# A two-stage kernel on eight cores: the norm, scaling and gate of each token tile moved into the attention stream, and the expert weight loads with it

## The chip, the cores and the metric

The kernel runs on all 8 cores of one Trainium2 chip. Each core works on its own sequence of 2048 tokens, with no traffic between cores. The metric is the device time of the slowest core, in microseconds, from several runs of the kernel.

## What is computed

For each sequence x of 2048 tokens by 1024 values, with 16 heads and chunks of 512 tokens (a chunk sees itself and the chunk before it):

```python
x1 = x + layernorm(attention(layernorm(x)) @ w_out)
xn = layernorm(x1)
t  = xn * rsqrt(mean(xn * xn) + 1e-5) * norm_scale
logits = t @ gate_w + gate_b                # 8 experts
top_v, top_i = top_k(logits, 2); w = softmax(top_v)
moe = sum over the 2 experts of w * (swiglu(t @ w1 + b1) @ w2 + b2)
y  = x1 + layernorm(xn + moe)
```

The inner width of an expert is 2048.

## The kernel before

The program has two blocks, one after the other. In each, every engine runs its own list of instructions, and semaphores join them.

**Attention.** One list, ORDER (`schedule`, line 48), sets the order of the work on all engines. Each entry has a time in slots, and every engine walks through the same sorted list and does its own part of each entry. A slot g is one pair of heads of one chunk (8 slots a chunk, 4 chunks). In slot g stand the score maxima of pair g ("q"), the exponentials and products of pair g-2 ("k", "av", 16 units, 8 in the first chunk), the projections of the next pair ("qp", "kp", "v"), and in four slots of each chunk (p = 3 to 6) the output projection of a 128-token tile of the chunk before ("o", two halves of 512 columns). The last chunk's four tiles are done behind the last slot. After "o" comes `residual` (line 138): statistics of the output (L409 to L414 on VectorE), the reciprocal root by Ln and Exp on ScalarE (L436, L438), the scaling (L420) and the add to x (L423), and the store of x1. The output halves pass through PSUM bank psP1, which the v projection uses too, and ScalarE copies them to the one buffer tmpa (L465) when the add of the tile before is done. "xr" loads the residual rows to xre (two buffers), "xl" the input of a later chunk to xln. SyncE issues these loads and stores (L259, L274, L280) and the small copies of shift rows (L267). Meanwhile Pool has queued casts of all expert weights from f32 to bf16 in DRAM, which the DMA engines carry out during attention.

**Between the stages.** The second block waits for the x1 stores, reads all of x1 back as xres (L729), takes the statistics of 16 tiles (L1010, L1011) and then, tile by tile: VectorE multiplies by the norm scale (qb, L1033), ScalarE writes t2 in bf16 (L952) and xn (L959), which SyncE stores (L734, L736), TensorE transposes qb in f32 (L844) and multiplies it with the gate (L879, `pe_gate`). Then VectorE works out the top two experts of each token and the lists of tokens per block of 128 rows (L1043 to L1216), in which each expert has whole blocks; 39 blocks are run in any case.

**Experts.** Each block has 4 units. A unit is an up projection of 1024 columns (L911), the swiglu on VectorE and ScalarE, transposes (L921) and a down projection (L932) two units later. The up weights of units 0 and 1 are in wupa (two transfers), those of units 2 and 3 in wupc, the down weights in wdn (two transfers). Pool fetches them by indirect DMA from a table of rows (L758); where a block has the expert of the block before, the index lies out of bounds and nothing is moved. The wupc part is fetched ahead from the f32 weights to a second half of wupc ("stage") and copied home by VectorE (`dve_home`, L1269). At which block of an expert the two stages for the next one are asked for is set in line 1203.

Pool's first loads stand in `pool_moe`: wupc and wupa when x1 is stored (L778, L782), wdn, b1 and b2 behind the last gate (L788 to L791), then the gather of the tokens (L762).

Of the kernel before, what the change touches and what calls it, by code (L numbers as in the profile page):

```python
# [15 lines left out]
C = S // W  # L16
# [34 lines left out]
def schedule():  # L51
# [31 lines left out]
    for g in range(C * KC + 2):  # L83
# [8 lines left out]
        if g > 1:  # L92
            nu = units(g - 2)
            for n in range(nu):
# [3 lines left out]
                if n % (nu // 2) == nu // 2 - 1:  # L98
                    add(t + 0.2, "rec", g - 2, 2 * n // nu)
                    add(t + 0.24, "ao", g - 2, 2 * n // nu)  # L100
        if last:
            continue
# [4 lines left out]
        if outs:  # L107
            kinds.append(("o", c - 1, p - 3, 0))
# [6 lines left out]
        if outs:  # L115
            kinds.append(("o", c - 1, p - 3, 1))
# [7 lines left out]
        for i, kind in enumerate(kinds):  # L124
            group(g + t0 + i * w, g + t0 + (i + 1) * w, *kind)
# [12 lines left out]
def residual(add, t, c, j):  # L138
    add(t - 0.3, "xr", c, j)
# [3 lines left out]
    add(t + 1.6, "x1s", c, j)  # L143
# [5 lines left out]
def build_nc():  # L149
# [42 lines left out]
    icol = sb("icol", [128, 1], F32)  # L192
    mark = sb("mark", [128, 8], F32)
# [10 lines left out]
    o_mm, oe_ok, ovar, oinv, x1_ok = sem("o_mm"), sem("oe_ok"), sem("ovar"), sem("oinv"), sem("x1_ok")  # L204

# [38 lines left out]
    srow = [sA(f"srow{i}", [16, 128], BF16) for i in range(2)]  # L244

# [5 lines left out]
    def sp_attn(e):  # L251
        e.dma_start(out=gwt[:, :], in_=gw_d[:, :]).then_inc(par_in, 16)
        e.dma_start(out=gbt[:, :], in_=gb_d[:, :]).then_inc(par_in, 16)
        for what, *a in ORDER:
# [14 lines left out]
            elif what == "xr":  # L269
                c, j = a  # L270
                tt = 4 * c + j
                if tt >= 2:
                    e.wait_ge(x1_st[j % 2], 16 * (tt // 2))
                e.dma_start(out=xre[:, (j % 2) * D:(j % 2 + 1) * D],  # L274
                            in_=x_d[tt * 128:(tt + 1) * 128, :]).then_inc(xr_in[j % 2], 16)
            elif what == "x1s":
# [4 lines left out]
                            in_=xre[:, (j % 2) * D:(j % 2 + 1) * D]).then_inc(x1_st[j % 2], 16)  # L281

# [38 lines left out]
    def dve_attn(e):  # L321
# [17 lines left out]
        for what, *a in ORDER:  # L339
# [64 lines left out]
            elif what == "ostat":  # L404
# [4 lines left out]
                e.bn_stats(ost[:, 0:6], tmpa[:, 0:512])  # L409
                e.bn_stats(ost[:, 6:12], tmpa[:, 512:1024])  # L410
# [4 lines left out]
            elif what == "oadd":  # L415
# [4 lines left out]
                e.tensor_scalar(tmpa[:, :], tmpa[:, :], ost[:, 12:13], ost[:, 15:16], OP.subtract, OP.mult)  # L420
                e.wait_ge(xr_in[j % 2], 16 * (tt // 2 + 1))
                e.drain()
                e.tensor_tensor(x, x, tmpa[:, :], OP.add).then_inc(x1_ok, 1)  # L423

    def act_attn(e):
        for what, *a in ORDER:
# [32 lines left out]
            elif what == "oevict":  # L459
# [26 lines left out]
    def pe_attn(e):  # L486
        e.wait_ge(const_ok, 1)
        last = {}
        for what, *a in ORDER:
# [38 lines left out]
            elif what == "o":  # L528
                c, j, h, dk = a
                tt = 4 * c + j  # L530
                if dk == 0:
# [6 lines left out]
                    last[1] = (oe_ok, 2 * tt + h + 1)  # L538
# [4 lines left out]
                if dk == KC - 1:  # L543
                    mm.then_inc(o_mm, 1)
            elif what == "q":
# [100 lines left out]
    xres = at("xres", [128, NT * D], F32, spare)  # L646
# [691 lines left out]
```

## Time and profile before

| | us |
|---|---|
| median of 3 runs | 2099.02 (2092.96 to 2167.85) |
| the profiled execution | 2101.08 |
| span of its slowest core, 4 | 2099.1 |
| TensorE busy | 1585.7 (76%) |
| VectorE busy | 1198.3 (57%) |
| ScalarE busy | 722.3 (34%) |

Times in the profile are microseconds from the span's start. Busy time is the sum over an engine's instructions; a matmul's end is modelled, so that a busy TensorE isn't one at its peak. The granted clock is a share of 2.4 GHz; 0.50 is 1.2 GHz. A row of the timeline has start, duration, engine, line, operation, output and inputs, and in brackets the idle time ahead of it with what ended it.

### The profile page before, as it was taken

The page shows a single profiled execution, that of the slowest core. Times are in us where ns is not written, and L with a number is a line of the kernel's source. Part 1 is how long each engine was busy: PE and PEld are TensorE (multiplying, and loading weights), DVE is VectorE, ACT ScalarE, POOL GpSimd, SP SyncE. Part 2 cuts the span into 40 slices and gives each one's busy share as a digit, 9 for nine tenths or more (in the row PEclk, how much of TensorE's full clock was granted, in tenths as well). Part 3 has the DMA queues.
Part 4 walks back from the last instruction along what each step waited for, and adds up shares of the span by engine and source line. Part 5 has one row for each costly group of instructions (what it writes and reads, how often), then busy time and mean ns, then how long its engine had stood idle before and what let it go on. Part 6 is the DMA issues. An engine that isn't in the chain of part 4 may idle for free.

```text
span 2099.1 us, 28099 instructions; the slowest of 8 cores (2048.8 to 2099.1 us)
## 1 busy us (share of the span) xinstructions
PE 1585.7 (76%) x8168; PEld 746.3 (36%) x8168; DVE 1198.3 (57%) x1721; ACT 722.3 (34%) x1295; POOL 578.8 (28%) x481
## 2 busy tenths in 40 slices
PE   0677688888888876049498979897985999999930
PEld 0223233333323322049243434343442444444410
DVE  6355566546655652243665747464753667667647
ACT  0144355555555545035032313221321232233223
POOL 3000000000000000000145645454553555655525
PEclk9899999999999988555599989898998999999975
DMA  9999999999999901853558776878699544552385
GB/s 166 122 130 115 110 142 145 122 124 136 143 117 122 129 31 61 221 210 153 193 102 280 122 269 149 244 144 248 112 261 271 140 65 85 174 145 32 56 263 216
DMA packets 100496, 318.53 MB, mean 152 GB/s; under 512 B 40768, under 2 KB 46912, under 8 KB 92416
## 3 DMA queue, kind: packets, MB, share of 16 engines
q0 software_dynamic: 78352, 244.73, 64.0%
q1 hardware_dynamic: 22000, 72.01, 10.6%
q8 instruction: 75, 1.23, 0.3%
q14 instruction: 69, 0.57, 0.1%
HBM read 960.27 MB, written 116.92 MB: 513 GB/s over the span
## 4 chain that ended last, share of the span: by engine, by line
PE 53%; DMA 14%; DVE 13%; issue 7%; DVEq 6%; POOL 3%; ACT 2%; another core or an unknown queue 1%; ACTq 1%; POOLq 0%; SPq 0%
PE psU L911 18%; PE psY L932 9%; DMA wupa<-wub,dni 8%; DVE mxv L379 6%; PE psP L511 4%; PE psS L559 3%; PE psT L581 2%; PE psV L879 2%; DMA wdn<-wdb,dni 2%; PE psO L600 2%; PE psS L560 2%; PE psS L562 2%; DVEq L1252 2%; PE psP L523 2%; PE psP L540 1%
## 5 line engine op out<-in xcount | busy, mean ns | idle before, releaser
L911 PE MATMUL psU<-wupa,xfm 128*128 128x512 bf16 x1248 | 299.8, 396 | 80.4 <-DMA wupa<-wub,dni 79.1
L379 DVE TENSOR_REDUCE mxv<-psS 128x1 f32<-128x768 f32 (+7 forms) x256 | 228.1, 891 | 196.0 <-PE psS L562 194.7
L474 ACT ACTIVATE attnT<-psT 128x512 bf16<-128x512 f32 x448 | 221.9, 507 | 297.8 <-PE psT L584 129.7
L932 PE MATMUL psY<-wdn,hf 128*128 128x512 bf16 x1248 | 296.8, 381 | 10.2 <-DMA wdn<-wdb,dni 8.2
L969 ACT ACTIVATE gt<-gt 128x512 f32<-128x512 f32 x156 | 98.3, 630 | 583.5 <-DVE gt L1225 574.4
L911 PE MATMUL psU<-wupc,xfm 128*128 128x512 bf16 x1248 | 282.1, 379 | 0.0
L1225 DVE TENSOR_TENSOR gt<-psU,b1bc 128x512 f32<-128x512 f32 x156 | 107.7, 690 | 297.3 <-PE psU L911 277.4
L511 PE MATMUL psP<-t1fm,wqk 128*128 128x512 bf16 x512 | 184.4, 400 | 26.9 <-DVE kaug L373 22.4
L911 PEld LDWEIGHTS psU<-wupa,xfm 128*128 128x128 bf16 x1248 | 122.9, 101 | 224.9 <-issue 105.8
L1269 DVE COPY wupc<-wupc 128x8192 bf16 x76 | 174.6, 2297 | 48.5 <-issue 26.8
L778 POOL DMA_DIRECT2D wupc<-wuc x2 | 1.5, 772 | 703.1 <-DMA x<-xre 703.1
L932 PEld LDWEIGHTS psY<-wdn,hf 128*128 128x128 bf16 x1248 | 121.9, 98 | 159.5 <-issue 14.8
L758 POOL DMA_INDIRECT wdn<-wdb,dni x76 | 143.9, 1894 | 100.6 <-PE psY L932 80.1
L581 PE MATMUL psT<-qaug,kaug 128*128 128x512 bf16 x448 | 155.5, 348 | 17.4 <-ACT attnT L474 16.5
L911 PEld LDWEIGHTS psU<-wupc,xfm 128*128 128x128 bf16 x1248 | 118.9, 98 | 128.8
L769 POOL DMA_INDIRECT zt<-ysb,sidx x39 | 95.7, 2455 | 223.3 <-ACT ysb L998 203.8
L600 PE MATMUL psO<-attnT,vbuf 128*128 128x512 bf16 x448 | 155.2, 347 | 0.2 <-ACT attnT L474 0.2
L559 PE MATMUL psS<-kaug,qaug 64*128 64x512 bf16 x192 | 76.0, 396 | 79.9 <-DVE mxv L379 74.1
L975 ACT COPY hf<-psV 128x512 bf16<-128x512 bf16 x156 | 91.0, 584 | 81.0 <-PE psV L921 55.8
L1233 DVE SCALAR_TENSOR_TENSOR ht<-gt,lt 128x512 bf16<-128x512 f32 x156 | 108.6, 696 | 13.7 <-PE psV L921 1.2
L1226 DVE SCALAR_TENSOR_TENSOR lt<-psU,b1bc 128x512 f32<-128x512 f32 x156 | 106.1, 680 | 0.0
L844 PE MATMUL psU<-idf,qb 128*128 128x128 f32 x128 | 30.0, 416 | 90.9 <-DVE qb L1033 90.9
(232 smaller groups left out, 2180.3 us busy)
## 6 DMA issues: line engine op xcount, KB each, us to landing
wub<-wua POOLq DMA_DIRECT2D x8, 4096.0 KB, 381.2
wdb<-wdn POOLq DMA_DIRECT2D x8, 4096.0 KB, 418.0
xln<-x SPq DMA_DIRECT2D x16, 512.0 KB, 14.9
xre<-x SPq DMA_DIRECT2D x16, 512.0 KB, 14.6
x<-xre SPq DMA_DIRECT2D x16, 512.0 KB, 12.8
xres<-x SPq DMA_DIRECT2D x4, 2048.0 KB, 42.5
zt<-xnr SPq DMA_DIRECT2D x16, 512.0 KB, 2.6
x1b<-x SPq DMA_DIRECT2D x16, 512.0 KB, 11.1
```

The source lines that it names most:

```text
L379: e.tensor_reduce(mxv[:, 8 * (g % 2) + n:8 * (g % 2) + n + 1], psS[:, klo:512 + 128 * (n % 4 + 1)], AX.X, OP.max).then_inc(mx_ok, 1)
L474: e.activation(attnT[:, (u % NA) * W + qs:(u % NA + 1) * W], psT[u % 2][:, qs:512], AF.Exp).then_inc(p_ok, 1)
L511: mm = e.matmul(psP[0][:, :], wqk[:, m:m + 128], t1fm[c % 2][:, kc * W:(kc + 1) * W], start=(kc == 0), stop=(kc == KC - 1))
L559: e.matmul(psS[:, 0:512], q, kaug[0:64, h0:h0 + W], start=True, stop=True)
L581: mm = e.matmul(psT[u % 2][:, qs:512], kaug[:, h0:h0 + 128], qaug[:, q0 + qs:q0 + W], start=True, stop=(kq < 4))
L600: e.matmul(psO[hh][:, qs:512], vb[:, v0:v0 + 128], attnT[:, (u % NA) * W + qs:(u % NA + 1) * W], start=(n % nk == 0), stop=(n % nk == nk - ...
L758: e.indirect_dma_start(out=dst, out_offset=None, in_=table[:, :], in_offset=bass.IndirectOffsetOnAxis(ap=idx, axis=0), bounds_check=most, ...
L911: mm = e.matmul(psU[n % 2][:, g * 512:(g + 1) * 512], xfm[b % 2][:, kc * B:(kc + 1) * B], w[:, w0 + kc * 1024 + g * 512:w0 + kc * 1024 + ( ...
L932: mm = e.matmul(psY[:, t * 512:(t + 1) * 512], hf[m % 2][:, c * B:(c + 1) * B], wdn[u // 2][:, u % 2 * DW + c * D + t * 512:u % 2 * DW + c ...
L1225: e.tensor_tensor(g[:, :], ps[:, 0:512], b1bc[b % 2][:, u * 1024:u * 1024 + 512], OP.add).then_inc(g_ok, 1)
L1233: e.scalar_tensor_tensor(ht[n % 2][:, :], g[:, :], CSAT, l[:, :], OP.min, OP.mult).then_inc(h_ok, 1)
L1269: e.tensor_copy(wupc[:, j * UW:(j + 1) * UW], wupc[:, ds(src, UW)]).then_inc(cp_ok, 1)
```

## The change

**In attention.** `residual` gets a second part for each tile: statistics of x1 in xre (xstat), the reciprocal root (xrstd), the two scales (xscale, xsinv), xn = (x1 - mean) * rstd by ScalarE into the buffer of the output (tmpa, or a quarter of xln for the last chunk), its store (xns), qb by VectorE (xq), t2 by ScalarE and its store. `gating` adds for each half of a tile four f32 transposes into psP1, a copy to SBUF by ScalarE, four gate matmuls into psP1 and an eviction (second half: add) to lgr by VectorE. It stands two slots after the tile's output projection. The two halves of "o" now follow each other at the end of the kinds of a slot. The eviction of a tile's first output half waits for the store of the tile before (`xn_st`), in place of the add. "xr" moves from 0.3 before the slot to 0.05 behind its start and waits for xn and qb of two tiles ago as well.

**Between the stages.** The read back and the loops over 16 tiles are gone; routing starts from lgr. Pool waits for the stores of x1, xn and t2, and then issues all loads: wupa, b1, b2, wdn, wupc.

**Experts.** The stages are asked for at 1/4 and 1/2 of an expert's blocks, and not at 1/2 and 3/4.

```diff
@@ schedule
-        if outs:
-            kinds.append(("o", c - 1, p - 3, 0))
...
-            kinds.append(("o", c - 1, p - 3, 1))
+            kinds += [("o", c - 1, p - 3, 0), ("o", c - 1, p - 3, 1)]
...
+            if gated and kind[0] in ("qp", "kp"):
+                gating(add, g + t0 + i * w, w, od - 1, op - 3, 0 if kind[0] == "qp" else 1)
@@ residual
-    add(t - 0.3, "xr", c, j)
+    add(t + 0.05, "xr", c, j)
...
-    add(t + 1.6, "x1s", c, j)
+    add(t + 1.25, "x1s", c, j)
+    add(t + 1.26, "xstat", c, j)
+    add(t + 1.32, "xrstd", c, j)
+    add(t + 1.40, "xscale", c, j)
+    add(t + 1.46, "xsinv", c, j)
+    add(t + 1.48, "xn", c, j)
+    add(t + 1.5, "xns", c, j)
+    late = 0.42 if c < C - 1 else 0.0
+    add(t + 1.54 + late, "xq", c, j)
+    add(t + 1.56 + late, "t2", c, j)
+    add(t + 1.58 + late, "t2s", c, j)
...
+def gating(add, t, w, c, j, h):
+    add(t + 0.3 * w, "qT", c, j, h)
+    add(t + 0.45 * w, "qTe", c, j, h)
+    add(t + 0.98 * w, "gate", c, j, h)
+    add(t + 1.05 * w, "ge", c, j, h)
@@ sp_attn, xr
+                    e.wait_ge(xn_ok, tt - 1)
+                    e.wait_ge(q_ok, tt - 1)
@@ sp_attn
+            elif what == "xns":
...
+                e.wait_ge(xn_ok, tt + 1)
+                e.dma_start(out=zt_d[tt * 128:(tt + 1) * 128, :], in_=otmp(c, j)).then_inc(xn_st, 16)
@@ act_attn, oevict
-                if h == 0 and tt >= 1:
-                    e.wait_ge(x1_ok, tt)
-                e.copy(tmpa[:, h * 512:(h + 1) * 512], out_bank(c, j, h)).then_inc(oe_ok, 1)
+                if h == 0 and 1 <= tt and c < C - 1:
+                    e.wait_ge(xn_st, 16 * tt)
+                e.copy(otmp(c, j)[:, h * 512:(h + 1) * 512], out_bank(c, j, h)).then_inc(oe_ok, 1)
@@ pe_attn
+            elif what == "qT":
...
+                e.wait_ge(*last[1])
+                e.wait_ge(q_ok, tt + 1)
+                for kc in range(4):
+                    tr = e.transpose(psP[1][:, kc * 128:(kc + 1) * 128], qb[:, h * 512 + kc * 128:h * 512 + (kc + 1) * 128], idf[:, :])
+                tr.then_inc(qT_mm, 1)
+                last[1] = (qTe_ok, 2 * tt + h + 1)
+            elif what == "gate":
...
+                for kc in range(4):
+                    mm = e.matmul(psP[1][:, 0:E], qT[:, kc * 128:(kc + 1) * 128], gwt[:, (4 * h + kc) * E:(4 * h + kc + 1) * E],
+                                  start=(kc == 0), stop=(kc == 3))
+                mm.then_inc(g_mm, 1)
+                last[1] = (ge_ok, 2 * tt + h + 1)
@@ pool_moe
+        e.wait_ge(xn_st, 16 * NT)
+        e.wait_ge(t2_st, 16 * NT)
+        e.wait_ge(wbf_st[0], 32)
+        for u in range(NP):
+            e.dma_start(out=wupa[u][:, :], in_=wub_d[u * 128:(u + 1) * 128, :]).then_inc(up_in[u], 16)
+        e.dma_start(out=b1bc[0][:, :], in_=b1_d[0:1, :].broadcast_to([128, U * 1024])).then_inc(b1_in[0], 16)
+        e.dma_start(out=b2bc[:, :], in_=b2_d[0:1, :].broadcast_to([128, D])).then_inc(b2_in, 16)
+        for j in range(NP):
+            e.dma_start(out=wdn[j][:, :], in_=wdb_d[j * 128:(j + 1) * 128, :]).then_inc(dn_in[j], 16)
         for j in range(NP):
             e.dma_start(out=wupc[:, j * UW:(j + 1) * UW], in_=wuc_d[j * 128:(j + 1) * 128, :],
                         max_dma_last_dim=8192).then_inc(up_in[NP + j], 16)
-        e.wait_ge(wbf_st[0], 32)
...
-        e.wait_ge(g_mm, NT)
...
@@ dve_moe
-            e.scalar_tensor_tensor(cv[:, :, j], s["nb"], float(2 + j), s["kk"], OP.mult, OP.add)
+            e.scalar_tensor_tensor(cv[:, :, j], s["nb"], float(1 + j), s["kk"], OP.mult, OP.add)
```

Three places show how instructions have moved. The first is ScalarE in the second chunk, in the slots with an output projection (attnT are the exponentials, tmpa the copies of the output halves, rec the reciprocals). Before:

```order
L465 COPY tmpa<-psP 128x512
L474 ACTIVATE attnT<-psT 128x384
L430 ACTIVATE lmv<-lmv 128x1
L432 ACTIVATE lmv<-lmv 128x1
L474 ACTIVATE attnT<-psT 128x256
L474 ACTIVATE attnT<-psT 128x128
L448 ACTIVATE qaug<-psP 64x512 x2
```

and now, from the xn operation (L579) on, with L562 as the copy of an output half and L587 as t2:

```order
L579 ACTIVATE tmpa<-xre,xsc 128x1024
L603 ACTIVATE attnT<-psT 128x512 x3
L611 ACTIVATE rec<-psO 64x512
L613 ACTIVATE rec<-rec 64x512
L603 ACTIVATE attnT<-psT 128x512 x2
L562 COPY tmpa<-psP 128x512
L603 ACTIVATE attnT<-psT 128x384
L603 ACTIVATE attnT<-psT 128x256
L562 COPY tmpa<-psP 128x512
L603 ACTIVATE attnT<-psT 128x128
L587 ACTIVATE t2r<-qb,xss 128x1024
```

The first output half was copied early in the slot; now it comes late, behind xn, which writes the same buffer, and both halves stand close together.

The second is SyncE in the same slots, one turn of its transfers. Before:

```order
L259 DMA xln<-x 128x1024
L280 DMA x<-xre 128x1024
L274 DMA xre<-x 128x1024
L267 DMA qaug<-srow 1x8x128 x2
```

and now (L333 is the t2 store, L299 xl, L316 xr, L322 the x1 store, L328 the xn store, L307 the shift rows):

```order
L333 DMA t<-t2r 128x1024
L299 DMA xln<-x 128x1024
L316 DMA xre<-x 128x1024
L322 DMA x<-xre 128x1024
L328 DMA zt<-tmpa 128x1024
L307 DMA qaug<-srow 1x8x128 x2
```

Two stores have come in, and the residual load has moved ahead of the x1 store.

The third is TensorE behind the last slot, the four tiles of the last chunk. Before, four times the output projection of a tile:

```order
L540 MATMUL psS<-woutb,aout 128x512 x16
L540 MATMUL psT<-woutb,aout 128x512 x16
L540 MATMUL psS<-woutb,aout 128x512 x16
L540 MATMUL psT<-woutb,aout 128x512 x16
```

and now (L670 is the output projection, L681 the transposes, L691 the gate):

```order
L670 MATMUL psS<-woutb,aout 128x512 x16
L670 MATMUL psT<-woutb,aout 128x512 x6
L681 MATMUL psP<-idf,qb 128x128 x4
L670 MATMUL psT<-woutb,aout 128x512 x6
L691 MATMUL psP<-gwt,qT 128x8 x4
L670 MATMUL psT<-woutb,aout 128x512 x2
L681 MATMUL psP<-idf,qb 128x128 x4
L670 MATMUL psT<-woutb,aout 128x512 x2
L691 MATMUL psP<-gwt,qT 128x8 x4
```

Transposes and gates of a tile stand between the output matmuls of the next.

## Rows read from the trace of the kernel before

**Rows 1.** Spans and mean granted clock of the cores

```profile
core 4: 2099.1 us, clock 0.886
core 5: 2096.2 us, clock 0.886
```

**Rows 2.** Stretches: length, busy PE PEld DVE ACT POOL, clock, DMA share, GB/s

```profile
445.70:468.80 23.10, 18.68 (x89) 6.75 (x89) 11.41 (x15) 11.97 (x25) 0.00 (x0) 0.93 0.99 139
...
518.10:544.30 26.20, 22.23 (x114) 8.95 (x113) 17.85 (x27) 13.71 (x31) 0.00 (x0) 0.93 0.99 145
```

**Rows 3.** Timeline of core 4, from the last gate to the first expert matmul

```profile
1000.82 0.29 DVE L1043 TENSOR_TENSOR lg<-psV,ss 128x128 f32<-128x128 f32 x1 [5.87 <-PE psV L879]
...
1033.33 1.31 POOL L762 DMA_INDIRECT xtm<-t,gidx  x1 [29.74 <-DVEq L1179]
...
1039.54 8.87 PE L911 MATMUL psU<-wupa,xfm 128*128 128x512 bf16 x32 [1.35 <-ACT xfm L1002]
```

**Rows 4.** Timeline of PE where it waits for wupa: two of core 4, two of 5

```profile
1219.81 5.73 PE L911 MATMUL psU<-wupa,xfm 128*128 128x512 bf16 x16 [15.76 <-DMA wupa<-wub,dni]
...
1547.46 5.74 PE L911 MATMUL psU<-wupa,xfm 128*128 128x512 bf16 x16 [5.25 <-DMA wupa<-wub,dni]
...
1539.15 5.22 PE L911 MATMUL psU<-wupa,xfm 128*128 128x512 bf16 x16 [13.95 <-DMA wupa<-wub,dni]
...
1849.47 5.30 PE L911 MATMUL psU<-wupa,xfm 128*128 128x512 bf16 x16 [4.36 <-DMA wupa<-wub,dni]
```

**Rows 5.** Timeline of core 4 behind the last slot, VectorE

```profile
822.96 0.69 DVE L409 BATCH_NORM_STATS2 ost<-tmpa 128x6 f32<-128x512 f32 x1 [7.43 <-ACT tmpa L465]
...
828.86 0.69 DVE L409 BATCH_NORM_STATS2 ost<-tmpa 128x6 f32<-128x512 f32 x1 [1.31 <-ACT tmpa L465]
...
831.33 0.81 DVE L420 TENSOR_SCALAR tmpa<-tmpa,ost 128x1024 f32<-128x1024 f32 x1 [0.67 <-ACT ost L438]
832.22 1.23 DVE L423 TENSOR_TENSOR xre<-xre,tmpa 128x1024 f32<-128x1024 f32 x1
```

**Rows 6.** Timeline of core 4, norm and gate between the stages

```profile
920.36 0.18 DVE L1019 TENSOR_TENSOR vr<-xmv,xrr 128x16 f32<-128x16 f32 x1 [1.98 <-ACT xrr L942]
...
921.82 0.18 DVE L1026 TENSOR_TENSOR ss<-vr,xrr 128x16 f32<-128x16 f32 x1 [0.70 <-ACT vr L946]
921.95 2.48 DVE L1033 SCALAR_TENSOR_TENSOR qb<-xres,xmv,nsb 128x1024 f32<-128x1024 f32 x2
...
962.06 1.95 PE L844 MATMUL psU<-idf,qb 128*128 128x128 f32 x8
...
963.80 3.42 PE L879 MATMUL psV<-gwt,qT 128*128 128x8 f32 x16
```

**Rows 7.** DMA issues: count, KB of each as written, median us to landing

```profile
wupc<-wuc POOLq DMA_DIRECT2D x2, 2048.0 KB, 31.9
wupa<-wub POOLq DMA_DIRECT2D x2, 2048.0 KB
...
b1bc<-b POOLq DMA_DIRECT2D x1, 2048.0 KB
```

**Rows 8.** Stretches of core 4, columns as in rows 2

```profile
750.00:760.00 10.00, 8.14 (x35) 2.87 (x34) 3.98 (x6) 3.65 (x8) 0.00 (x0) 0.85 0.00 1
...
950.00:960.00 10.00, 10.00 (x50) 10.00 (x49) 3.39 (x4) 5.50 (x7) 0.00 (x0) 0.50 0.39 157
...
1010.00:1020.00 10.00, 0.00 (x0) 0.00 (x0) 9.49 (x14) 0.00 (x0) 0.00 (x0) 0.50 1.00 360
```

**Rows 9.** Timeline of core 4, one tile's transposes and gate at full clock

```profile
928.69 1.07 PE L844 MATMUL psU<-idf,qb 128*128 128x128 f32 x8
...
929.60 2.53 PE L879 MATMUL psV<-gwt,qT 128*128 128x8 f32 x16
```

**Rows 10.** The x1 store, L280, five of them from 500 to 700 us

```profile
DMA to landing us min/median/max: 12.6/13.5/18.0
```

**Rows 11.** The residual load, L274, six of them from 240 to 500 us

```profile
DMA to landing us min/median/max: 14.1/21.2/21.8
```

More of the change, by code:

```diff
@@ L100, in schedule @@
                     add(t + 0.24, "ao", g - 2, 2 * n // nu)
+        od, op = (g - 2) // KC, (g - 2) % KC
+        gated = g > 1 and od > 0 and 3 <= op < 7
+        if gated and g + 1 >= C * KC:
+            for h in range(2):
+                gating(add, g + 0.1 + 0.4 * h, 0.3, od - 1, op - 3, h)
         if last:
@@ L142, in residual @@
     add(t + 1.2, "oadd", c, j)
-    add(t + 1.6, "x1s", c, j)
+    add(t + 1.25, "x1s", c, j)
[9 more added lines that the diff above has]
+    add(t + 1.58 + late, "t2s", c, j)
+    if c == C - 1:
+        for h in range(2):
+            gating(add, t + 1.6 + 0.2 * h, 0.2, c, j, h)
+def gating(add, t, w, c, j, h):
[3 more added lines that the diff above has]
+    add(t + 1.05 * w, "ge", c, j, h)
 ORDER = schedule()
@@ L244, in build_nc, with otmp @@
     srow = [sA(f"srow{i}", [16, 128], BF16) for i in range(2)]
+    nsb = sA("nsb", [128, D], F32)
+    qb = sA("qb", [128, D], F32)
+    qT = sA("qT", [128, D // 2], F32)
+    t2r = sA("t2r", [128, D], BF16)
+    xst = sA("xst", [128, 16], F32)
+    xsc = sA("xsc", [128, 8], F32)
+    def otmp(c, j):
+        return tmpa[:, :] if c < C - 1 else xln[:, j * D:(j + 1) * D]
     def out_bank(c, j, h):
@@ L281, in sp_attn @@
                             in_=xre[:, (j % 2) * D:(j % 2 + 1) * D]).then_inc(x1_st[j % 2], 16)
+            elif what == "xns":
+                c, j = a
+                tt = 4 * c + j
+                e.wait_ge(xn_ok, tt + 1)
+                e.dma_start(out=zt_d[tt * 128:(tt + 1) * 128, :], in_=otmp(c, j)).then_inc(xn_st, 16)
+            elif what == "t2s":
+                c, j = a
+                tt = 4 * c + j
+                e.wait_ge(t2_ok, tt + 1)
+                e.dma_start(out=t2_d[tt * 128:(tt + 1) * 128, :], in_=t2r[:, :]).then_inc(t2_st, 16)
     def pool_attn(e):
@@ L873, in pe_moe @@
                 pe_xT(e, n // U + 1)
-    def pe_gate(e, tt):
-        e.wait_ge(qTa_ok, tt + 1)
-        e.wait_ge(qTb_ok, tt + 1)
-        for kc in range(KC):
-            mm = e.matmul(psV[0][:, tt * E:(tt + 1) * E], qT[tt % 2][:, kc * 128:(kc + 1) * 128],
-                          gwt[:, kc * E:(kc + 1) * E], start=(kc == 0), stop=(kc == KC - 1))
-        mm.then_inc(g_mm, 1)
     def pe_xT(e, b):
@@ L1115, in dve_moe @@
         e.tensor_copy(posi[:, :], s["pf"])
-        e.wait_ge(xn_ok, NT)
         e.drain()
```

210 lines of the change are left out of this document (101 added, 109 removed).

## The prediction

> **What bounds the kernel now.** I read the spans of the cores first, then the busy time by stretch of core 4, the slowest, then the timeline where attention ends, then the waits of the expert stage. The reader is to see three stages that are bounded by different things.
>
> Core 4 spans 2099.1 us and core 5 2096.2, the others less [rows 1]; the profiled execution took 2101.08 us, 2.0 above the span and 2.1 above the median of 2099.02.
>
> Attention, up to some 822 us, runs in slots of 22 to 26 us. A slot without output projection lasts 23.1 us with TensorE busy 18.7, VectorE 11.4; one with it, with the statistics of the next chunk and a residual, lasts 26.2 with TensorE 22.2, VectorE 17.9, ScalarE 13.7 [rows 2]. TensorE is at 81 and 85%, so a slot is mostly its work.
>
> From there to the first expert matmul at 1039.54 [rows 3] is a gap in which x1 is stored, read back, normed and gated: TensorE idle till 923, then 70 us of nothing but transposes and gate matmuls at 5.0 us a tile, then 39 us of routing. That gap is what the change attacks.
>
> In the expert stage a block of 128 rows needs about 22.7 us (by the distance of two changes four blocks apart, less the wait), the code runs 39 blocks, and the losses stand where the expert changes: TensorE waits there for the first half of the new weights.
>
> **Part 1: the gap closes to the tail of attention.** Twelve tiles leave it; the last four remain and run in series, since VectorE has each step of a tile before the next tile's statistics. One tile: from the first statistics to the end of the residual add 4.6 us (828.86 to 833.45); the second statistics with their ScalarE pair 2.5, as the first (828.86 to 831.33) [rows 5]; the short operations with the second ScalarE pair 1.5 (920.36 to 921.82), the scale and the product 1.4 [rows 6]. That is 10.0. Then two halves of transpose, copy, gate and eviction: at the low clock 1.0 for four transposes (1.95 for eight) and 1.7 for the gate half (3.42 for sixteen passes) [rows 6], 0.9 for the copy with its handoffs, 0.3 for the eviction; with the next tile's output matmuls that stand between (six of them longer than the copy they cover, the rest inside it) 10.1 in all, and at full clock 6.0. I take 9, as the clock was 0.50 as soon as TensorE idled in this region, so 19 a tile and 17 for the last: three times 19 and 17 is 74 us from the first statistics at 823 [rows 5], so the last gate ends at 897 and not at 1000.8 [rows 3].
>
> **Part 2: the loads become the end of the gap.** Pool's loads now wait for the last t2 store, about 4 us before that gate ends, so 893. They are 11.0 MB of bf16 and f32 (wupa 2, wdn 2 and b1 one transfer of 2048 KB, b2) and 4.2 MB of wupc written from 8.4 MB of f32 [rows 7]. Before, wupc, wupa and xres, 21.5 MB on their wider side, filled the DMA engines from 849 to 912: 341 GB/s, and b1 with wdn ran at 360 GB/s [rows 8]. So 19.4 MB take 57 us, to 950. Routing needs 32.5 us from the gate to the token gather (1000.82 to 1033.33) [rows 3], so the gather is issued at 929.5, in the same queue behind the loads; it lands with them, and 4 us later, at 954, the first expert matmul runs, where 1039.5 was. Gain 85.5. If the gather could overtake, routing would set it, 897 + 39 = 936: 18 more.
>
> **Part 3: what the attention stream pays in engine time.** Per tile it takes TensorE 1.1 + 2.0 to 2.5 = 3.3 us at full clock [rows 9], VectorE 4.4 (1.8 statistics, 0.8 short ones, 1.4 scale and product, 0.4 evictions) and ScalarE some 4.4 (two pairs, xn, t2, two copies). The two slots of rows 2 differ by 3.5 us of TensorE and 6.4 of VectorE and by 3.1 in length, 0.9 per TensorE microsecond. So 3.0, and 0.5 for what is new in kind: both output halves now follow each other on psP1, and after each gate half TensorE waits for VectorE's eviction. 3.5 x 12 = 42 us. Ends: 2 a tile if VectorE's added time costs nothing (24), and 8 if both chains of handoffs stand in full (96). I take 42, as rows 2 are the nearest.
>
> On the clock the row is plain: granted 0.50 from 950 to 960 with TensorE busy 100% on transposes and gates [rows 8]. The Trainium skill (TensorE: Matmul & The Clock Gate, section What's actually happening) has a busy TensorE get its full clock back; here it did not. By the rule the four tail tiles would take 6 us for their gate halves where the rows say 10, some 12 us in all.
>
> **Part 4: the wait that the change adds.** tmpa is now also the source of the xn store, and ScalarE may evict the next tile's first output half only when that store has landed (before, it waited for the add). In the order, only five exponentials and a reciprocal pair stand between the xn operation and that eviction, some 7 us. A store under the background casts takes 12.6, 13.5 in the median, up to 18.0 us [rows 10]. And the queue serves one transfer after another: loads issued right behind another took 21.2 and 21.8 where the shortest took 14.1, so 6.7 us for each transfer ahead [rows 11]. Count from the issue of the x1 store, T; the xn store is issued at T+7 and the eviction due at T+14. In a chunk's first such slot xln and xre were issued before and are through at T+7, x1 lands at T+14, xn at T+21. In the second t2, xln and xre are issued at T-8.5 and land at T+5, +12 and +18.5, x1 at +25, xn at +32. In the third xln is missing: xn at +26. Waits of 7, 18 and 12, 37 us a chunk. It hits the first two chunks' tiles; by the third the casts are done (DMA was idle from 750 on [rows 8]) and a store lands at once. ScalarE is in order and holds all exponentials behind it; TensorE stands at the second output half, which needs that eviction. Of 74 us I count 66, since TensorE may run one or two matmuls on. Ends: 0, if ScalarE's backlog hides them, and 80 with slow clock after each. The residual load xre, which SyncE now issues 0.35 of a slot later and behind the new stores, costs nothing: it lands some 19 to 22 us after its issue, and the add that needs it comes 1.15 slots, some 30 us, after it. Queued behind the new stores on SyncE are also the shift rows, which are due 1.24 slots later.
>
> The Trainium skill (DMA: Bandwidth & Descriptors, section Queues, rings and completion order) says that each DMA engine takes turns between queue rows by packets. It speaks against this change: a store then gets one turn for each of the casts'. Rows 10 and 11 agree with it.
>
> **Part 5: stages at 1/4 and 1/2.** An expert of n blocks asked for the two later quarters of the next expert's weights at blocks n/2 and 3n/4, now n/4 and n/2. With n = 3 or 4 the second fell in the last block, 4.2 MB of f32, some 12 us, ahead of wupa in the queue. From the distances between waits core 4 has n = 3, 4, 4, 4, 5, 2, 9 and core 5 has 6, 7, 3, 4, 3, 3, 6. Changes after four blocks waited 15.8 and 14.0 (five such, 10 to 16), after five or six 5.3 and 4.4 [rows 4]. On core 5 four changes fall from 55 to 17, a gain of 38; but n = 3 now asks at its first block, where its own wdn and b1 are still coming: 9 us each by the same bytes, 27. Net 11. On core 4 the same count gives 25. For core 5 the ends are 35 and -10.
>
> **The sum**, on core 5, which becomes the slowest: 2096.2 - 85.5 + 42 + 66 - 11 = 2107.7 us of span; plus 2.0 and less 2.1 to stand beside the median, 2108 us. Core 4's span comes to 2097, though it was the longer one before. The gain in the gap is real and is given back inside attention.
>
> **Rivals.**
> - A, the store waits don't bind: ScalarE's slack (14 of 26 us busy) and reordered handoffs swallow them. 2108 - 66 = 2042, with 5 to 10 for the rest of it 2050. For it: idle of ScalarE is ample. Against: TensorE has nothing else to run there. Chance 0.25.
> - B, slower: VectorE becomes the bound of attention slots. It would be busy 17.9 + 4.4 = 22 of 26 us and stand between TensorE and ScalarE in each of eight handoffs a tile; at 8 us a tile 54 more, 2162. It decides from 5.5 us a tile on, where the slowdown passes the measurable. Chance 0.15.
> - C, the gather overtakes the loads: 2090. Against: rows 11, where transfers of one queue land one after another. Chance 0.15.
> - The forecast, 0.45.
>
> **How the numbers follow.** A measurement of this kernel tells 2% from no change, 2057 to 2141. Faster: most of A and a little of C with it, 0.25. Slower: B, and the forecast with its clock cost, 0.16. Within: 0.59. The range is 2042 to 2150: it leaves out A with cheap handoffs and most of B. The likeliest case's own range is 2080 to 2135.
>
> **What would show it.** In the profile after: ScalarE's tmpa copy waiting for the zt store, 5 to 20 us, six times, and none in the third chunk; slots with a gate 3 to 4 us longer apart from that; the last four tiles 17 to 20 us apart; the first expert matmul waiting for the gather some 20 us after its issue and standing near 1060; wupa waits of 5 us where n is 4. Wrong would be: tmpa waits under 3 us (then A), no slot longer than 30 us, or a first expert matmul before 1010.

## The result, and the profile after the change

The change made the kernel slower. Ten runs of the changed kernel have a median of 2152.77 us (2138.94 to 2279.65), ten of the kernel before beside them 2101.86 us (2092.96 to 2207.48). The ratio is 1.0238, with a 95% interval of 1.0202 to 1.0274. The longest times on both sides come from executions in which one die of the chip ran at a lower clock, and all ratios here leave such executions out. The forecast was 2108 us with a range of 2042 to 2150. The gap between the last slot and the first expert matmul does shrink, from 256 to 182 us in the medians over the cores, but attention is 139 us longer and not 108, and the first expert matmul comes 64 us later than before and not 22.

The spans of the cores come first, as in [rows 1]. Core 1, which was the shortest at 2048.8 us, is now the longest, and core 5 went from 2096.2 to 2133.0. Which core is the longest changes from execution to execution: in those behind the ratio it was core 6 in six of ten.

```profile
core 1: 2139.6 us, clock 0.895
...
core 4: 2122.3 us, clock 0.896
core 5: 2133.0 us, clock 0.899
core 6: 2115.0 us, clock 0.902
```

**Attention.** The shift row transpose (L568 before, L718 after) runs once a slot, so its last one marks the end of the last full slot. The first line is core 4 before the change, the second the same core after it.

```profile
L568 PEld LDWEIGHTS psS<-idb,hl x32: 85/85/88, 88.8 to 785.4; 128*16 128x16 bf16 x32
```

```profile
L718 PEld LDWEIGHTS psS<-idb,hl x32: 85/85/88, 86.3 to 924.5; 128*16 128x16 bf16 x32
```

Over the eight cores the median of this mark goes from 785 to 924, 139 us. The slots show where. The two slots of [rows 2] lasted 23.1 and 26.2 us. Now the windows of three slots of core 1 are: two in the second chunk, and one in the last chunk, where the casts are done.

```profile
core 1: us, PE busy (x) PEld busy (x) DVE busy (x) ACT busy (x) POOL busy (x), PEclk, DMA share, GB/s
331.47:377.77 46.30, 29.89 (x138) 13.32 (x138) 21.52 (x39) 17.22 (x39) 0.00 (x0) 0.78 1.00 138
377.77:425.91 48.14, 28.73 (x138) 13.13 (x137) 21.51 (x39) 17.64 (x39) 0.00 (x0) 0.79 1.01 139
840.05:868.11 28.06, 23.25 (x131) 11.28 (x130) 18.39 (x33) 17.09 (x37) 0.00 (x0) 1.00 0.18 67
```

A slot of 26 us has become one of 46 to 48, and no engine is busy for more than 30 us of it. Most of what was added is waiting. The waits of core 1 from 100 to 900 us (engine and line, what it waited for, us in total, times, longest) name it.

```profile
DVE ost L462 <- ACT tmpa L562: 102.2, 11, 18.0
...
PE psP L670 <- ACT tmpa L562: 64.5, 12, 13.4
...
ACT tmpa L562 <- DMA zt<-tmpa: 50.2, 6, 12.3
...
PE psP L652 <- DVE lgr L517: 22.9, 9, 5.2
```

ScalarE's copy to tmpa waits for the xn store exactly six times, 50.2 us in all, and TensorE (L670) and VectorE (L462) wait for that copy. The longest but one in full, as the timeline of ScalarE and then of SyncE's queue on core 1:

```profile
378.42 1.13 ACT L603 ACTIVATE attnT<-psT 128x512 bf16<-128x512 f32 x2
390.64 0.59 ACT L562 COPY tmpa<-psP 128x512 f32<-128x512 f32 x1 [11.09 <-DMA zt<-tmpa]
```

```profile
371.37 0.33 SPq L328 DMA_DIRECT2D zt<-tmpa  x1
```

The store is issued at 371.37 and the copy that needs it can start at 390.64, 19 us later. Windows of 6 us over the stall show what TensorE pays on top.

```profile
378.00:384.00 6.00, 1.23 (x6) 0.38 (x6) 2.07 (x4) 1.53 (x3) 0.00 (x0) 0.79 1.00 158
384.00:390.00 6.00, 0.00 (x0) 0.00 (x0) 0.00 (x0) 0.00 (x0) 0.00 (x0) 0.50 1.05 155
390.00:396.00 6.00, 4.63 (x17) 2.07 (x18) 0.00 (x0) 1.47 (x4) 0.00 (x0) 0.57 1.03 111
```

All engines stand still from 384 to 390, and when TensorE runs again its granted clock is 0.57 for the next 6 us.

**Between the stages.** The last four tiles begin at 967.21, 986.78, 1006.91 and 1024.56, and the last logits are there at 1043.1. Then Pool's loads and gather on core 1:

```profile
1042.98 0.16 DVE L520 TENSOR_TENSOR lgr<-lgr,psP 128x8 f32<-128x8 f32 x1 [4.22 <-PE psP L691]
```

```profile
1044.38 1.08 POOL L908 DMA_DIRECT2D wupa<-wub  x2 [896.57 <-issue]
...
1047.52 1.53 POOL L914 DMA_DIRECT2D wupc<-wuc  x2
...
1075.59 1.32 POOL L889 DMA_INDIRECT xtm<-t,gidx  x1 [26.53 <-DVEq L1226]
```

```profile
1107.86 1.01 PE L995 MATMUL psV<-idb,xtm 128*128 128x128 bf16 x8 [35.45 <-DMA xtm<-t,gidx]
...
1110.23 9.58 PE L1015 MATMUL psU<-wupa,xfm 128*128 128x512 bf16 x32 [1.36 <-ACT xfm L1084]
```

Before, the gather was issued at 1033.33 and the first expert matmul ran 6 us later [rows 3]. Now TensorE waits 35.45 us for the same gather, and the first expert matmul stands 67 us behind the last logits.

**Experts.** Core 4's waits for wupa were 79.1 us in 10 and are 48.8 in 17; the single ones of 14 to 16 us in [rows 4] are gone. From its first expert matmul to the end the core needs 1015.5 us, and needed 1059.6.

### The profile page after: what moved, and what is told of

The parts are those of the page before. It is cut to its first block, busy times and chain, and to the rows that moved or that the text cites. A ratio compares the mean times of both kernels' runs of the same rounds, so it can differ in the third digit from the quotient of the medians.

```text
span 2139.6 us, 28532 instructions; the slowest of 8 cores (2115.0 to 2139.6 us)
## 1 busy us (share of the span) xinstructions
PE 1589.5 (74%) x8168; PEld 731.5 (34%) x8168; DVE 1208.2 (56%) x1827; ACT 740.7 (35%) x1371; POOL 581.3 (27%) x481
## 4 chain that ended last, share of the span: by engine, by line
PE 25%; DMA 15%; POOL 4%; issue 3%; DVEq 2%; DVE 2%; ACT 0%; POOLq 0%; SPq 0%; ACTq 0%
PE psU L1015 16%; DMA wupa<-wub,dni 10%; PE psY L1036 7%; DVEq L1299 2%; DMA wupc<-wuc,sti 2%; DMA xtm<-t,gidx 1%; POOL wdn L885 1%; PE psV L1025 1%; DMA wdn<-wdb,dni 1%; POOL wupc L885 1%; DMA b2bc<-b,b2i 1%; PE psV L995 1%; POOL xtm L889 1%; POOL b1bc L885 0%; DMA zin<-zt 0%
## 5 line engine op out<-in xcount | busy, mean ns | idle before, releaser
L640 PE MATMUL psP<-t1fm,wqk 128*128 128x512 bf16 x512 | 189.8, 405 | 28.2 <-DVE kaug L425 24.2
L1036 PEld LDWEIGHTS psY<-wdn,hf 128*128 128x128 bf16 x1248 | 121.8, 98 | 159.1 <-issue 14.6
L731 PE MATMUL psT<-qaug,kaug 128*128 128x512 bf16 x448 | 160.0, 358 | 11.4 <-ACT attnT L603 10.8
L750 PE MATMUL psO<-attnT,vbuf 128*128 128x512 bf16 x448 | 160.7, 359 | 0.3 <-ACT attnT L603 0.2
L896 POOL DMA_INDIRECT zt<-ysb,sidx x39 | 89.8, 2302 | 223.6 <-ACT ysb L1080 203.7
L670 PE MATMUL psP<-woutb,aout 128*128 128x512 bf16 x192 | 73.4, 431 | 71.5 <-ACT tmpa L562 64.5
L652 PE MATMUL psP<-wvb,t1fm 128*128 128x512 bf16 x256 | 98.0, 431 | 24.0 <-DVE lgr L517 22.9
```

Of the source, the lines that this page charges most:

```text
L640: mm = e.matmul(psP[0][:, :], wqk[:, m:m + 128], t1fm[c % 2][:, kc * W:(kc + 1) * W], start=(kc == 0), stop=(kc == KC - 1))
L731: mm = e.matmul(psT[u % 2][:, qs:512], kaug[:, h0:h0 + 128], qaug[:, q0 + qs:q0 + W], start=True, stop=(kq < 4))
L750: e.matmul(psO[hh][:, qs:512], vb[:, v0:v0 + 128], attnT[:, (u % NA) * W + qs:(u % NA + 1) * W], start=(n % nk == 0), stop=(n % nk == nk - ...
L1036: mm = e.matmul(psY[:, t * 512:(t + 1) * 512], hf[m % 2][:, c * B:(c + 1) * B], wdn[u // 2][:, u % 2 * DW + c * D + t * 512:u % 2 * DW + c ...
```

## The experiments

Of attention, what is compared is the median over the eight cores of the mark above, 785 before and 924 after.

### Two buffers

```diff
-    NQ, NA, NO, NKB = 4, 4, 16, 12
+    NQ, NA, NO, NKB = 4, 4, 13, 12
...
-    tmpa = sA("tmpa", [128, D], F32)
+    tmpa = sA("tmpa", [128, 2 * D], F32)
...
-                if h == 0 and 1 <= tt and c < C - 1:
-                    e.wait_ge(xn_st, 16 * tt)
+                if h == 0 and 2 <= tt and c < C - 1:
+                    e.wait_ge(xn_st[j % 2], 16 * (tt // 2))
```

> The changed kernel with two buffers tmpa, so that ScalarE's eviction of a tile waits for the xn store of two tiles ago and not of the last (room for it: the ring of attention outputs has 13 places for 16). Stall theory: the six waits at the tmpa copy are gone; the last shift row matmul of attention, at 926.7 on core 1 where the kernel before has 785.3 (141 later), comes at 820 to 840, so 35 to 55 later than before, and the time is 2153 - 95 = 2058 us (2045 to 2075). Rival, handoffs (my rival B): VectorE and the psP1 handoffs hold the stream and the waits only sit in their shadow; then at most the 50 us go that ScalarE is seen to wait, attention ends at 875 or later, and the time is 2100 us or more.

The ratio to the kernel before is 0.9906 (0.9865 to 0.9947), 2083 us beside its 2102.8, and not the 2045 to 2075 of the stall theory. Attention ends at 862, so 77 after the kernel before. The six waits for the store are gone, and 62 us of attention with them. That is below what the stall theory said (some 87 to 107) and above the rival (at most 50), so neither holds as it was put. The waits cost a little more than ScalarE's 50 us of standing, which fits the low clock behind each, and 77 us are left that the waits don't explain, where the prediction had 42. That the smaller ring of attention outputs (13 places for 16) causes part of the 77 is unlikely: the run further down with the casts behind attention keeps all 16 and ends attention at 862 too. On core 4:

```profile
327.78:363.86 36.08, 27.23 (x135) 12.59 (x138) 21.53 (x39) 16.99 (x39) 0.00 (x0) 0.86 1.01 155
363.86:399.06 35.20, 26.39 (x135) 12.57 (x137) 21.53 (x39) 17.52 (x39) 0.00 (x0) 0.90 1.01 148
773.67:801.74 28.07, 22.99 (x129) 11.27 (x130) 18.40 (x33) 17.09 (x37) 0.00 (x0) 1.00 0.18 67
```

The windows are of the same three slots: 46 and 48 us became 36 and 35, the third stayed. Slots that have a gate and the norm of the next chunk cost 10 us more than before, slots with a gate alone 3 to 4. One reason shows in the timeline of VectorE and of TensorE in the middle of the second slot:

```profile
379.25 0.69 DVE L484 BATCH_NORM_STATS2 xst<-xre 128x6 f32<-128x512 f32 x1
...
381.08 1.22 DVE L431 TENSOR_REDUCE mxv<-psS 128x1 f32<-128x1024 f32 x1
382.39 0.69 DVE L398 BATCH_NORM_STATS2 lst<-xln 128x6 f32<-128x512 f32 x1
...
384.50 0.17 DVE L517 COPY lgr<-psP 128x8 f32<-128x8 f32 x1 [0.30 <-issue]
```

```profile
385.02 0.58 PE L652 MATMUL psP<-wvb,t1fm 128*128 128x512 bf16 x1 [3.97 <-DVE lgr L517]
```

TensorE waits 3.97 us for a copy of 8 columns that takes 0.17, because on VectorE the statistics of x1 and of the next chunk stand ahead of it.

### The store on a queue of its own

```diff
@@ sp_attn, "xns": left out
@@ act_attn, "xn"
+                e.wait_ge(xn_ok, tt + 1)
+                e.dma_start(out=zt_d[tt * 128:(tt + 1) * 128, :], in_=otmp(c, j)).then_inc(xn_st, 16)
```

> The changed kernel, one tmpa, with the xn store issued by ScalarE on its own DMA queue in place of SyncE's, so that it isn't behind the x1 store. First-in-first-out theory (Part 4 of the prediction, 6.7 us for each transfer ahead): the store lands some 13 us after its issue in place of 19, the six waits fall from 8 to 11 us each to 2 to 5, and the time falls by 30 to 45 us to some 2115. Rival, turns (the casts of the background slow each store, whatever its place in its queue): landing stays at 17 to 20, the waits stay, 2153 within 8 us.

The ratio is 1.0109 (1.0068 to 1.015), 2126 us, which is nearer to the first theory's 2115 than to the rival's 2153. The profile says otherwise. The issue rows of core 4 from 300 to 480 us, with the median from issue to landing last, of the changed kernel and of this one:

```profile
zt<-tmpa SPq DMA_DIRECT2D x4, 512.0 KB, 15.2
```

```profile
zt<-tmpa ACTq DMA_DIRECT2D x4, 512.0 KB, 14.6
```

The landing stayed, the waits of core 4 went from 49.1 to 42.6 us, and attention ends at 915, 8 us earlier. Most of the gain came in a place that the edit didn't touch: the 16 last residual adds took 56 us on seven cores of the changed kernel and 38 here. The first-in-first-out theory falls: with a queue that nothing else uses the store lands only 0.6 us earlier.

### The casts behind attention

```diff
         for i in range(E):
+            if i == 1:
+                e.wait_ge(av_mm, KCUM[C * KC])
             r0 = i * NP * 128
```

> The changed kernel, one tmpa, with the casts of experts 1 to 7 queued when attention ends, so that the stores have the DMA engines to themselves; all else as it is. The expert stage will wait for the casts, so only the attention part is read. Turns theory, after the own queue for the xn store left its landing at 14.6 us where it was 15.2: the casts make the landing, it falls to about 3 us, no tmpa copy waits, and attention ends as with two buffers, 855 to 870. If it ends under 840, the casts cost the stream more than these waits; if at 900 or more, the waits aren't the stores' landing.

The time of 2584 us, a median of two executions, is that of an expert stage that waits for its casts. In attention the same issue row reads:

```profile
zt<-tmpa SPq DMA_DIRECT2D x4, 512.0 KB, 2.6
```

A store lands in 2.6 us, no tmpa copy waits for one, and attention ends at 862, as with two buffers. So the background casts alone make 15 us out of 2.6, and no other cost of theirs shows at the end of attention.

### No gate in the stream

Two buffers, and additionally:

```diff
 def gating(add, t, w, c, j, h):
+    if c < C - 1:
+        return
...
```

> Two buffers, and the transposes, copies and gate matmuls of the first 12 tiles left out (their logits are made up numbers, so routing and the expert stage differ and only the attention part is read); the norm of each tile with its statistics, scales, xn, qb, t2 and stores stays. It splits the 75 to 82 us by which attention ends later with two buffers. Gate theory (TensorE's added work and the psP1 handoffs carry it, as Part 3 has it): attention's last shift matmul comes within 25 us of the kernel before, 785 to 810. VectorE theory (the statistics and products in VectorE's queue carry it, ahead of the score maxima that TensorE's next scores wait for): 820 to 850, so 35 to 65 later than before, although TensorE has no new work at all.

This kernel leaves out the gate of 12 tiles, so that only its attention can be read. Attention ends at 828, 43 us after the kernel before, with no new work at all on TensorE. The gate of the 12 tiles, with the waits for its evictions, is worth the other 34. The windows of the same three slots on core 4:

```profile
329.81:360.40 30.59, 24.01 (x114) 9.15 (x114) 21.18 (x37) 16.77 (x37) 0.00 (x0) 0.89 1.00 149
360.40:390.79 30.39, 23.96 (x114) 9.22 (x114) 21.14 (x37) 16.75 (x37) 0.00 (x0) 0.89 1.00 150
749.38:775.87 26.49, 20.39 (x107) 8.15 (x106) 18.22 (x31) 16.22 (x35) 0.00 (x0) 1.00 0.30 100
```

TensorE has the matmuls of a slot of the kernel before and no more, and yet the slot is 4.5 us longer than the 26 of then. VectorE is busy 21 of 30 us, so it isn't full. The VectorE theory's range holds, but that VectorE's list alone carries the 43 us doesn't follow from the end of attention, since this kernel also keeps the new work on ScalarE and the two output halves right behind each other. The trace splits it. From the twelfth shift row transpose to the last, core 4 of the kernel before and of this one:

```profile
296.06:785.44 489.38, 399.75 (x1998) 154.97 (x1998) 291.52 (x415) 258.30 (x535) 0.00 (x0) 0.94 0.91 120
```

```profile
300.31:831.62 531.31, 417.81 (x1998) 157.69 (x1998) 328.56 (x531) 292.13 (x606) 0.00 (x0) 0.91 0.88 128
```

The stretch is 42 us longer. For 18 of them TensorE is busy with the same 1998 matmuls, at a granted clock of 0.91 in the mean and not 0.94. In the rest it waits: for VectorE 91 us in place of 76, for ScalarE 21 in place of 12. The largest rises are these, first before and then here:

```profile
PE psS L559 <- DVE mxv L379: 63.2, 92, 2.5
...
PE psP L540 <- ACT tmpa L465: 1.6, 3, 0.5
```

```profile
PE psS L717 <- DVE mxv L435: 72.5, 87, 3.1
...
PE psP L678 <- ACT tmpa L569: 13.7, 12, 2.4
```

The first is a wait for score maxima, ahead of which VectorE's added work stands. The second, a microsecond for each of 12 tiles, is the second output half, which now stands right behind the first and waits until ScalarE has emptied the bank. No run moves only one of these, so what each would cost alone isn't shown.

### The first logits evicted by ScalarE

Two buffers, and additionally:

```diff
@@ act_attn
+            elif what == "ge" and a[2] == 0:
+                e.wait_ge(g_mm, 2 * tt + 1)
+                e.copy(lgr[:, tt * E:(tt + 1) * E], psP[1][:, 0:E]).then_inc(ge_ok, 1)
```

> The kernel with two buffers, and the first half of a tile's logits evicted by ScalarE in place of VectorE. With two buffers alone attention ended 75 to 82 us later than in the kernel before, 14 of them in the third chunk. VectorE queue theory: in the slots that have a gate and the norm of the next chunk, TensorE's v projection waits 4 us for an eviction of 0.17 us that stands behind 8 us of statistics on VectorE, and loses the clock with it (0.50 to 0.65 for 6 us); with ScalarE evicting, those slots fall from 35 to 36 us to about 31, attention ends 50 to 60 after that of before, and the time falls from 2083 to 2060 (2050 to 2068). Rival, busy VectorE (my rival B as I meant it): with 21.5 us of work VectorE sets these slots whichever engine evicts, the wait reappears at the next psS or psP handoff, and the time stays at 2078 or more.

The ratio is 0.9896 (0.9864 to 0.9927), 2079 us: nothing gained against two buffers that these runs can tell. Attention ends at 854, 8 us earlier and not 17 to 27. The slots of 35 to 36 us fell to 32 to 34, and not to 31. The wait of 3.97 us became 1.10, and another came up behind it:

```profile
378.73 0.38 PE L655 MATMUL psP<-wvb,t1fm 128*128 128x512 bf16 x1 [1.10 <-ACT lgr L597]
...
382.46 0.37 PE L712 MATMUL psS<-kaug,qaug 64*128 64x512 bf16 x1 [1.03 <-DVE mxv L431]
```

In time the rival holds: taking one small operation out of VectorE's queue brings 8 us in attention and nothing that the whole time shows.

### The stage times alone

In the changed kernel back to 1/2 and 3/4, and in the kernel before to 1/4 and 1/2:

```diff
-            e.scalar_tensor_tensor(cv[:, :, j], s["nb"], float(1 + j), s["kk"], OP.mult, OP.add)
+            e.scalar_tensor_tensor(cv[:, :, j], s["nb"], float(2 + j), s["kk"], OP.mult, OP.add)
```

> The changed kernel with the stages asked for at 1/2 and 3/4 of an expert again. Part 5 theory: the expert stage of core 5 becomes 11 us longer and of core 4 25 to 44; cores 0, 1 and 3 set the end, with changes from experts of 3 and 4 blocks too, so the time rises by 10 to 25 us, 2163 to 2178. Rival: stages were never what the changes waited for, 2153 within 4.

> The kernel before with only the new stage times, 1/4 and 1/2. Part 5 theory: core 5 gains 11 us and core 4 25 to 44, so that core 5 sets the end: 2102 - 12 = 2090 (2080 to 2095). Rival: no difference, 2102 within 4.

The first has a ratio of 1.0341 (1.0303 to 1.0378), 22 us over the changed kernel's 1.0238. The second has 0.9922 (0.9889 to 0.9954), 16 us faster than the kernel before. Both times lie in the ranges of the theory, 2163 to 2178 and 2080 to 2095, and somewhat above the 11 us of the forecast. Core by core the theory holds as well. In the medians over the executions, core 5 becomes 11 us longer in the first and core 4 30; in the second core 5 becomes 15 us shorter and core 4 44. The waits of core 4 for wupa in the expert stage are 86.6 us in the first (11 times, longest 26.8) and 47.5 in the second (14 times, longest 12.5).

### Early loads

wupa and the first wdn are loaded behind the last projections, b1 and b2 behind the last av matmul, the second wdn behind the last output matmul:

```diff
@@ pool_attn, end
+        e.wait_ge(v_mm, 8 * C)
+        e.wait_ge(qp_mm, C * KC)
+        e.wait_ge(kp_mm, C * KC)
+        for u in range(NP):
+            e.dma_start(out=wupa[u][:, :], in_=wub_d[u * 128:(u + 1) * 128, :]).then_inc(up_in[u], 16)
+        e.dma_start(out=wdn[0][:, :], in_=wdb_d[0:128, :]).then_inc(dn_in[0], 16)
...
```

> The changed kernel with the first loads as early as their room is free: wupa and the first wdn behind the last projections, b1 and b2 behind the last av matmul, the second wdn behind the last output projection; only wupc waits for the last stores, as before. Queue theory (Part 2): the token gather waited 31 us behind 19.4 MB; with 8.4 MB of f32 left it is through by the gather's issue, routing sets the first expert matmul, 35 to 41 us behind the last gate in place of 68, and the time falls by 24 to 30 us to 2125. Rival: the gather itself needs that long, or the early loads slow the last tiles' stores and residual loads by as much; 2145 or more.

The ratio is 1.013 (1.0093 to 1.0167), 23 us less than the changed kernel. It gains that although its attention ends at 932 and not at 924; whether the early loads cause this, as the rival has it, wasn't tested. On core 1 the last logits are there at 1051, and the gather is issued and used thus:

```profile
1083.09 1.32 POOL L905 DMA_INDIRECT xtm<-t,gidx  x1 [29.70 <-DVEq L1235]
```

```profile
1087.02 1.01 PE L1004 MATMUL psV<-idb,xtm 128*128 128x128 bf16 x8 [7.12 <-DMA xtm<-t,gidx]
...
1089.40 8.44 PE L1024 MATMUL psU<-wupa,xfm 128*128 128x512 bf16 x32 [1.36 <-ACT xfm L1093]
```

TensorE waits 7 us for the gather and not 35, and the first expert matmul stands 39 us behind the last logits, as Part 2 had it (39) for a gather that nothing holds up.

### The start of the last adds

```diff
-            e.wait_ge(zn_ok, tt + 1)
+            e.wait_ge(zn_ok, max(tt + 1, 3))
             e.tensor_tensor(x1b[tt][:, :], x1b[tt][:, :], zin[tt][:, :], OP.add).then_inc(out_ok, 1)
```

> The changed kernel with one wait longer: Pool starts the 16 residual adds at the end of the program when three tiles are normed, not one. It isn't part of the change; it tests where 20 us of difference between cores come from that stood in both kernels. Lock theory: in the slow cycle VectorE's small fmr operation starts just behind a Pool add and ends with it (2.17 us in place of 0.16), ScalarE then norms for 1.24 us and only then can Pool go on, 3.83 us a tile; with a lead Pool runs back to back at 2.34 us. First to last add falls from 56 to 35 us on all eight cores, and the time by 16 to 19 us, to 2135. Rival: the cycle falls back into 3.83 after the first tiles whatever the start, 2153.

The ratio is 1.0138 (1.0108 to 1.0169), 21 us less than the changed kernel where the lock theory had 16 to 19, and the 16 adds take 34.6 us on each of the eight cores. The section on the hardware tells the mechanism.

### All repairs together, and the small ones alone

> Two buffers, first logits by ScalarE, early loads, the later start of the last adds, all in the changed kernel. If the four gains are independent: 2153 - 70 - 23 - 27 - 18 = 2015 us (2000 to 2030), 4% under the kernel before. If the gains overlap (early loads beside the last tiles, expert loads at a new phase), 2030 to 2060.

The ratio to the kernel before is 0.9696 (0.967 to 0.9722): 2035 us, faster than both. It misses the 2015 by 20, about the 23 that the eviction by ScalarE was counted with and didn't bring. With the four gains as they were measured (70, 2, 23 and 21 us) the sum is 2036, so they add. The other kernel is the one before with the two edits that need no restructuring, stage times and last adds:

> The kernel before with stages at 1/4 and 1/2 and the later start of the last adds, the two edits that need no restructuring. If the two gains add: 2102 - 16 - 19 = 2067 us (2058 to 2074); then what the moved norm and gate bring with all repairs is 2067 - 2035 = 32 us. Rival: the slowest core is one that already had the fast end loop; 2075 or more.

It has 0.986 (0.9766 to 0.9953), so 2075 us with some 20 of uncertainty to either side. The 2067 lies in it and so does the rival's 2075, and the run doesn't tell them apart. Beside it the moved norm and gate with their repairs are worth 1.7% (0.9696 by 0.986), and with this interval anything from 0.7 to 2.6%.

## Why the prediction was wrong

**The sum for core 5.** The prediction put its first expert matmul 22.5 us later than before, and its span at 2107.7. It came 46.8 us later (1047.1 to 1093.9), and the span is 2133.0. The expert stage from there to the end became 10 us shorter, where 11 was forecast. So of the miss of 25 us on this core 24 lie ahead of the first expert matmul: 16 in attention, 9 in the gap. The whole miss is larger, 2153 against 2108. Over the executions core 5 has a median span of 2137, which is 29 of those 45 us; the other 16 come from taking core 5 for the slowest. On the other cores attention is longer still (139 in the median, against 124 on core 5), and each execution counts its slowest core.

**Part 3, what the attention stream pays in engine time: the step that failed.** It counted 3.0 us a tile for TensorE's transposes and gates and 0.5 for all that is new beside them, 42 us in all. Two buffers leave 77 us, 6.4 a tile: within the end of 96 that the part named, and beyond the 5.5 from which it saw rival B. The gate came out as sized, 34 us where 3.0 a tile are 36. The failed term is the 0.5 a tile, 6 us in all: without the gate, so with nothing new on TensorE, the stream still pays 43. The 4.4 us a tile of new work on VectorE and the 4.4 on ScalarE were counted as if they hid behind TensorE. On core 4 some 18 us of it are TensorE's old matmuls at a lower clock, 15 more waiting for VectorE and 10 more waiting for ScalarE, all of that at the second output half. What makes this split, the place in VectorE's list, the work on ScalarE or the moved output halves, stays open in part. The two slots of [rows 2] differ in TensorE by 3.5 us and in VectorE by 6.4, and both would fit their difference in length; the prediction took the engine that was busiest. Rival B named VectorE, but for being full, which it isn't (21.5 of 35 us), and at 8 us a tile; it had a chance of 0.15.

**Part 4, the added wait: right in kind and nearly in size, with a wrong price inside.** Six waits, none in the third chunk, TensorE at the second output half: as forecast. The total, 62 us with what follows each, stands beside the forecast 66. But single waits were 7.7, 11.1 and 5.3 in a chunk and not 7, 18 and 12. The count of 6.7 us for each transfer ahead in the queue, read from loads [rows 11], doesn't hold for this store: alone in its queue it lands after 14.6 us, and without casts after 2.6. That 50 us of ScalarE's waits cost 62 fits the clock behind each (0.57), which the part had only in its upper end: on core 4, from the twelfth shift row transpose to the last, the same 2254 matmuls keep TensorE busy for 457.6 us in the changed kernel and for 447.5 with two buffers and the eviction by ScalarE. That the total came near is in part luck: ScalarE's waits were 24 us shorter than counted (50 and not 74), and the clock made up for half of it. Rival A is out, since the waits do bind.

**Part 1 and Part 2, the gap.** The tail tiles stand 19.1 us apart (19 forecast) and the last takes 18.4 (17). The rows were right against the rule on the clock: in these four tiles the granted clock is 0.55 to 0.73 in the mean, and the gate halves take some 10 us. (The 12 us that the prediction names for the rule follow from its 9 a tile; from the 10 beside them it would be 16.) Two terms of the loads were off. On core 1 they were issued 1 us behind the last logits and not 4 us before the last gate, and they took 63 us and not 57, to 1107 (60 on core 4, 59 on core 5). The gather landed with them, as forecast. With this the stretch from the mark to the first expert matmul of core 1 shrank from 258.0 to 183.5 us, by 74.5 and not by 85.5. That the loads wait for the end of the first block as a whole, since VectorE's first instruction of the second block stands within 1 us of them, I read from the timeline and didn't test. Rival C is out: the gather didn't overtake.

**Part 5, the stages.** 16 us measured on the kernel before and 22 on the changed one, 11 forecast; on core 5, for which the sum was made, 15 and 11.

**The rule on turns.** The Trainium skill (DMA: Bandwidth & Descriptors, section Queues, rings and completion order) says that a DMA engine alternates between queue rows by packets. The landings of 15.2 us with casts, 14.6 with casts and a queue of its own, and 2.6 without casts agree with it: what delays the store is the casts in another queue, and not the transfers ahead in its own.

## What to carry to other kernels

Work that is added to a stream can't be sized by the busiest engine alone. Here work that was new only to VectorE and ScalarE, both idle for a third of a slot or more, cost 43 us, more than the 34 of the work that was new to TensorE. Look for the operation behind it that another engine waits for, in each engine's list, and for two uses of one bank that the new order puts side by side. A buffer that becomes the source of a store stays taken until the store lands, and beside background transfers that is many times its landing alone; give it a second buffer, as here for 62 us, before moving the store. When loads and a late, small, indexed transfer share a queue, issue the loads as early as each one's room is free, so that the small one isn't behind them.

## What the hardware showed unasked

A loop can have two speeds with the same instructions. At the end, for each of 16 tiles, VectorE works out fmr (one column), ScalarE norms, and Pool adds. The timeline of core 1 of the changed kernel:

```profile
2085.91 2.34 POOL L958 TENSOR_TENSOR x1b<-x1b,zin 128x1024 f32<-128x1024 f32 x1 [1.50 <-ACT zin L1075]
2085.98 0.15 DVE L1302 TENSOR_SCALAR frr<-fmv 128x1 f32<-128x1 f32 x1
2086.09 2.17 DVE L1309 SCALAR_TENSOR_TENSOR fmr<-fmv,frr 128x1 f32<-128x1 f32 x1
...
2088.35 1.24 ACT L1075 ACTIVATE zin<-zin,fmr,frr 128x1024 f32<-128x1024 f32 x1 [1.65 <-DVE fmr L1309]
...
2089.74 2.34 POOL L958 TENSOR_TENSOR x1b<-x1b,zin 128x1024 f32<-128x1024 f32 x1 [1.49 <-ACT zin L1075]
```

VectorE's fmr starts 0.18 us behind Pool's add and ends with it, at 2.17 us for an operation whose shortest is 0.147. ScalarE and Pool's next add follow in series, 3.83 us a tile. The tensor_scalar just ahead of it, under the same add, takes 0.15. When Pool has a tile in store, it runs back to back at 2.34 us a tile and the same blocking hides. The line view of core 1 (shortest, median and longest in ns, first and last start), first of the changed kernel and then of the one with the later start:

```profile
L958 POOL TENSOR_TENSOR x1b<-x1b,zin x16: 2332/2338/2342, 2078.2 to 2134.2; 128x1024 f32<-128x1024 f32 x16
```

```profile
L958 POOL TENSOR_TENSOR x1b<-x1b,zin x16: 2336/2342/2352, 2054.8 to 2089.3; 128x1024 f32<-128x1024 f32 x16
```

From first to last add it is 56.0 and 34.5 us. In each profile of the kernel before and of the changed one, seven cores were in the slow cycle and one in the quick one: core 1 before, core 6 after. So 21 of the 91 us that core 1 lost came from there. The Trainium skill (SBUF — State Buffer, section Who interferes with whom) says that a VectorE operation with two SBUF inputs and a Pool operation that reads SBUF exclude each other for a whole instruction; the fmr operation has two such inputs and the tensor_scalar one, and the trace agrees with it.
